# The next sequence's norm made in the second local phase, its head mixed with the last MLP

### What does this kernel compute?

```python
def layer(x, ...):                    # 2 layers in each local phase
    h = shift_token(x)                # channels 64..127 come from the token before
    q, k, v = split(h @ wqkv)         # 8 heads of 64
    q, k = l2norm(q) * qs, l2norm(k) * ksc
    q, k = rotary_xpos(q, k)
    o = local_attention(q, k, v)      # windows of 64: own and previous
    x = x + o @ wo
    h = norm(shift_token(x)) * lg + lb
    a, g = split(h @ w1 + b1)         # 341 each
    return x + (a * gelu(g)) @ w2 + b2

x = x + 0.5 * ffn(_layernorm(x))      # ffn: both layers
x = x + attention(_layernorm(x))      # 16 heads, causal, alibi
x = x + 0.5 * ffn(_layernorm(x))
```

### What was edited?

The loop body now begins at the first scores; norm and head of the first sequence stand ahead of the loop. The norm of the following sequence is computed in the second local phase into `z` (the space of the attention's `v`, free there): centring behind the phase's own norm, squares, variance, deviations and product within the head of its first layer. In the last layer the rounded input and its remainder are made from `z` in blocks 6 and 7 and within the MLP, and queries, keys, rotary and the transposes of block 0 are mixed with the MLP, as between two layers. The second half's down product and both residual sums come ahead of the loop's end. GpSimd copies `z` to `y` in the first layer of the next sequence and `xn` to `x` behind it. The last sequence does the same on an input of zeros, whose result is used by nothing. The core of the diff (ScalarE and VectorE ahead of the loop do the same head as TensorE there):

```diff
@@ gpsimd
+            def fresh_y(s):
+                pool.wait_ge(hl_done, s * (2 * LAYERS) * 3 + 3)
+                for b in range(2):
+                    pool.wait_ge(res_done, s * 4)
+                    product(y[:, half(b)], z[:, half(b)], ones[:, :]).then_inc(y_set, 1)
+
+            def fresh_x(s):
+                for b in range(2):
+                    pool.wait_ge(x_in, s * 16 + 16)
+                    pool.wait_ge(x_out, s * 16)
+                    product(x[:, half(b)], xn[:, half(b)], ones[:, :]).then_inc(x_ready, 1)
...
             with pool.Fori(0, SEQS) as s:
-                for b in range(2):
-                    pool.wait_ge(x_in, s * 16 + 16)
-                    pool.wait_ge(x_out, s * 16)
-                    product(x[:, half(b)], xn[:, half(b)], ones[:, :]).then_inc(x_ready, 1)
-                ffn(s, 0)
+                layer(s * (2 * LAYERS), range(3))
+                fresh_y(s)
+                layer(s * (2 * LAYERS), range(3, NB))
+                fresh_x(s)
+                layer(s * (2 * LAYERS) + 1)
                 attn(s)
-                ffn(s, 1)
+                for l in range(LAYERS):
+                    layer(s * (2 * LAYERS) + LAYERS + l)
+            layer(SEQS * 2 * LAYERS, range(2))
@@ tensor
+            def fresh_centre(s):
+                pe.wait_ge(x_in, s * 16 + 32)
+                for b in range(2):
+                    mm(psum[:, 4 + b, :], centre[:, :], xn[:, half(b)], start=True, stop=True).then_inc(cen_done, 1)
...
-                if below is None:
+                if below is None and not head:
                     queries_keys(0)
                     queries_keys(1)
                     turned(0)
+                    fresh_variance()
                     queries_keys(2)
+                    fresh_settled()
...
                 up(4)
                 if later is not None:
+                    if fresh:
+                        pe.wait_ge(ymlp_done[0], lay + 1)
                     later[2](0)
-                    later[0](2)
+                    if not fresh:
+                        later[0](2)
                 if entry is not None:
                     entry[1]()
                 up(5)
                 if entry is not None:
                     entry[2](lay)
-                if later is None:
+                if fresh:
+                    later[0](2)
+                if later is None or fresh:
                     down(1)
...
+            layernorm(0, xn, x_in, (16, 16))
+            queries_keys, _, turned = layer(0, 0, None)[0:3]
+            queries_keys(0)
+            queries_keys(1)
+            turned(0)
+            queries_keys(2)
             with pe.Fori(0, SEQS) as s:
-                layernorm(s * LNS, xn, x_in, (s * 16 + 16,) * 2)
+                def fresh_variance():
+                    for b in range(2):
+                        pe.wait_ge(lsq_done, (s * LNS + 3 + LAYERS) * 2 + b + 1)
+                        mm(psum[:, 6 + b, :], meanw[:, :], zsq[:, half(b)], start=True, stop=True).then_inc(var_done, 1)
+
+                def fresh_settled():
+                    pe.wait_ge(ln_done, (s * LNS + 3 + LAYERS) * 2 + 2)
+
                 at = attn(s)
                 ffn(s, 0, at)
                 at[-1]()
                 layernorm(s * LNS + 2 + LAYERS, x, att_done, [(s + 1) * (2 * APAIRS) + b - 1 for b in range(2)])
+                fresh_centre(s)
                 ffn(s, 1)
@@ scalar
                     squares(0)
+                    fresh_squares()
                     norms(0)
                     squares(1)
                     queries(0)
+                    fresh_deviations()
...
+                    if fresh and c in (NB - 2, NB - 1):
+                        for i in ((0, 1), (2,))[c - NB + 2]:
+                            later[0](i, z)
                     if c + 1 < NB:
                         queries(c + 1)
...
-                if later is not None:
+                if later is not None and not fresh:
                     later[0](0)
                     later[0](1)
                 deviations(1)
@@ vector
+                if below is None and not head:
+                    start(this, y)
+                    fresh_z()
...
                     if c == NB - 1:
                         scaled(0)
+                        if fresh is not None:
+                            later[0](0, z)
+                            later[0](1, z)
...
                 mlp_added(0)
-                if later is not None:
+                if fresh is not None:
+                    fresh(0)
+                    later[0](2, z)
+                elif later is not None:
                     later[0](0)
                     later[0](1)
...
-                if later is None:
+                if later is None or fresh is not None:
                     mlp_added(1)
+                if fresh is not None:
+                    fresh(1)
...
+                def fresh_z():
+                    for b in range(2):
+                        dve.wait_ge(rstd_done, (s * LNS + 3 + LAYERS) * 2 + b + 1)
+                        tt(z[:, half(b)], psum[:, 4 + b, :], rstd[:, b, :], ALU.mult).then_inc(ln_done, 1)
```

More of the change, by code:

```diff
@@ L135, in program @@
         x_out = sem("x_out")
+        y_set = sem("y_set")
         ones_set = sem("ones_set")
@@ L189, in lo @@
             return rows(1 - j)
+        z = v[:, 0, :, :].rearrange("p n d -> p (n d)")
+        zsq = v[:, 1, :, :].rearrange("p n d -> p (n d)")
         @block.sync
@@ L265, in product, with layer @@
                 return nc.gpsimd.tensor_tensor(to, a, b, ALU.mult)
-            def layer(lay, l):
+            def layer(lay, blocks=range(NB)):
                 n0 = lay * NB
@@ L282, in normalised @@
                     nc.gpsimd.tensor_tensor(heads, heads, by, ALU.mult).then_inc((rq_done, rk_done)[i], 1)
-                for n in range(NB):
+                for n in blocks:
                     rotated(n, 0)
@@ L288, in layer @@
                     normalised(n, 1)
-            def ffn(s, ph):
-                for l in range(LAYERS):
-                    layer(s * (2 * LAYERS) + ph * LAYERS + l, l)
+            def fresh_y(s):
[8 more added lines that the diff above has]
+                    product(x[:, half(b)], xn[:, half(b)], ones[:, :]).then_inc(x_ready, 1)
             def attn(s):
@@ L499, in layer, with blocks @@
                 return queries_keys, values, turned, scores, turned_probs, weighted, centred, variance, up, down
-            def blocks(this, lay, below, later, entry):
+            def blocks(this, lay, below, later, entry, head=False, fresh=False):
                 (queries_keys, values, turned, scores, turned_probs, weighted, centred, variance, up, down) = this
-                if below is None:
+                if below is None and not head:
                     queries_keys(0)
@@ L552, in blocks @@
                     entry[2](lay)
-                if later is None:
+                if fresh:
+                    later[0](2)
+                if later is None or fresh:
                     down(1)
             def ffn(s, ph, entry=None):
-                lay, ln = s * (2 * LAYERS) + ph * LAYERS, s * LNS + (1 if ph == 0 else 3 + LAYERS)
-                parts = [layer(lay + l, l, ln + l) for l in range(LAYERS)]
+                lay, ln = s * (2 * LAYERS) + ph * LAYERS, s * LNS + (1 if ph == 0 else 4 + LAYERS)
+                parts = [layer(lay + l, l, ln + l) for l in range(LAYERS)] + [layer(lay + LAYERS, 0, None)]
                 for l in range(LAYERS):
-                    blocks(parts[l], lay + l, parts[l - 1] if l else None, parts[l + 1] if l + 1 < LAYERS else None,
-                           entry if l + 1 == LAYERS else None)
+                    fresh = ph == 1 and l + 1 == LAYERS
+                    blocks(parts[l], lay + l, parts[l - 1] if l else None, parts[l + 1] if l + 1 < LAYERS or fresh else None,
+                           entry if l + 1 == LAYERS else None, ph == 0, fresh)
             def attn(s):
@@ L858, in layer, with rounded_h @@
                 n0 = lay * NB
-                def rounded_h(i):
+                def rounded_h(i, of=y):
                     t0, t1 = PIECES[i]
                     h0 = max(t0, 1)
-                    if i != 1:
+                    if of is y and i != 1:
                         act.wait_ge(ymlp_done[i // 2], lay)
-                    fn(hh[0:D, t0:t1], y[0:D, t0:t1], ACT.Copy)
-                    fn(hh[D:P, h0:t1], y[D:P, h0 - 1:t1 - 1], ACT.Copy).then_inc(hh_done, 1)
+                    if of is z:
+                        act.wait_ge(k_done, n0)
+                    fn(hh[0:D, t0:t1], of[0:D, t0:t1], ACT.Copy)
+                    fn(hh[D:P, h0:t1], of[D:P, h0 - 1:t1 - 1], ACT.Copy).then_inc(hh_done, 1)
                 def centred_squares(b):
@@ L922, in layer, with blocks @@
                 return rounded_h, squares, norms, queries, values, weights, turned, centred_squares, deviations, gelu
-            def blocks(this, first, later, entry):
```

(95 more changed lines are left out.)

### What did one profiled run look like?

One profiled execution on the slowest core, in us unless ns is written; L12 is line 12 of the kernel. 1 busy time (PEld: TensorE's weight loads), 2 busy tenths in 40 slices (PEclk: granted clock), 3 DMA queues, 4 the chain that ended last, 5 costly groups with the idle time before them and its releaser, 6 DMA issues. The chain is left out here.

```text
span 3082.8 us, 58621 instructions
## 1 busy us (share of the span) xinstructions
PE 2770.2 (90%) x19008; PEld 1657.4 (54%) x19136; DVE 2047.0 (66%) x4311; ACT 2006.0 (65%) x5037; POOL 1220.6 (40%) x1228
## 2 busy tenths in 40 slices
PE   6998999899799899988989989998998988999898
PEld 4664444466566444456656544445665654444565
DVE  7776666577676666657667666665767766665675
ACT  4775666577677566667767656666766766665675
POOL 3332555533332355553343235555324314555432
PEclk8999999899899999989999999999999999999899
DMA  3000111000000111000000011100001001110000
GB/s 111 1 1 20 37 36 34 2 1 2 32 1 1 33 36 35 23 2 1 1 33 1 1 36 37 36 19 2 1 1 33 1 1 36 37 36 20 1 1 8
DMA packets 41278, 58.28 MB, mean 19 GB/s; under 512 B 9169, under 2 KB 30289, under 8 KB 40785
## 3 DMA queue, kind: packets, MB, share of 16 engines
q1 hardware_dynamic: 41040, 55.21, 5.8%
HBM read 53.09 MB, written 2.10 MB: 18 GB/s over the span
## 5 line engine op out<-in xcount | busy, mean ns | idle before, releaser
L1022 ACT ACTIVATE aprobs<-psum,acol 128x512 f32<-128x512 f32 (+3 forms) x768 | 405.1, 577 | 387.6 <-PE psum L626 302.8
L313 POOL TENSOR_TENSOR acc<-acc,aprobs 128x512 f32<-128x512 f32 (+3 forms) x512 | 449.6, 900 | 295.4 <-ACT aprobs L1022 295.3
L1379 DVE CUSTOM_DVE_ANT_0 lsq<-psum,arow 128x512 f32<-128x512 f32 (+3 forms) x768 | 397.0, 554 | 239.7 <-PE psum L597 130.9
L273 POOL TENSOR_TENSOR rot<-rot,tsin 128x512 f32<-128x512 f32 x256 | 328.0, 1283 | 567.2 <-DVE tsin L1177 567.2
L914 ACT ACTIVATE psum<-psum,negm 128x128 f32<-128x128 f32 x1024 | 355.6, 360 | 61.4 <-DVE negm L1188 60.5
L282 POOL TENSOR_TENSOR rot<-rot,rn 128x512 f32<-128x512 f32 x256 | 262.1, 1045 | 256.5 <-ACT rn L899 256.1
L621 PE MATMUL psum<-aqq,akk 128*128 128x512 f32 (+3 forms) x768 | 323.7, 422 | 9.9 <-ACT aprobs L1022 5.1
L642 PE MATMUL psum<-aprobs,v 128*64 128x512 f32 (+3 forms) x1536 | 331.8, 510 | 0.0
L444 PE MATMUL psum<-pt,vw 64*128 64x128 f32 x2048 | 281.1, 283 | 22.0 <-ACT pt L919 22.0
L444 PEld LDWEIGHTS psum<-pt,vw 64*128 64x128 f32 x2048 | 244.5, 187 | 65.5 <-issue 40.2
L1188 DVE TENSOR_REDUCE negm<-psum 128x4 f32<-128x512 f32 x256 | 165.0, 686 | 158.6 <-PE psum L411 158.6
(11 more groups left out here) (142 smaller groups left out, 6050.7 us busy)
## 6 DMA issues: line engine op xcount, KB each, us to landing
arow<-a_rows SPq DMA_DIRECT2D x64, 512.0 KB, 4.8
awq<-a_proj SPq DMA_DIRECT2D x64, 64.5 KB, 1.9
xn<-xt SPq DMA_DIRECT2D x5, 512.0 KB, 3.3
tab<-tables SPq DMA_DIRECT2D x2, 1024.0 KB, 8.8
awv<-a_val SPq DMA_DIRECT2D x32, 64.0 KB, 3.8
abv<-a_bv SPq DMA_DIRECT2D x32, 64.0 KB, 3.8
awo<-a_out SPq DMA_DIRECT2D x32, 64.0 KB, 1.8
out<-x SPq DMA_DIRECT2D x4, 512.0 KB, 2.7
```

What stands on the lines that cost most here:

```text
L273: nc.gpsimd.tensor_tensor(r, r, tsin[:, i, :], ALU.add).then_inc((addq_done, addk_done)[i], 1)
L313: nc.gpsimd.tensor_tensor(to, to, new, ALU.add).then_inc(acc_done[j], 1)
L1022: fn(aprobs[:, c % 3, j, 0:qn], psum[:, 4 + j, 0:qn], ACT.Exp, bias=acol[:, q, j, kb:kb + 1], scale=D ** -0.5).then_inc(ap_done[j], 1)
L1379: last = nc.vector.tensor_tensor_reduce(junk[:, j, 0:kn], psum[:, bank + j, 0:kn], arow[:, j, k:k + kn], 1.0, -3e38, ALU.add, ALU.max, acc ...
```

### How fast was the old version?

| what | value |
|---|---|
| median of 3 runs | 3093.51 us (3093.16 to 3093.79) |
| the profiled execution's own time | 3084.65 us |
| its span | 3082.8 us |
| TensorE matmuls busy | 2770.2 us (90%) |
| VectorE busy | 2047.0 us (66%) |
| ScalarE busy | 2006.0 us (65%) |
| GpSimd busy | 1220.6 us (40%) |
| mean granted TensorE clock | 0.97 |

### What was predicted before the run?

The kernel was taken as bound around the change by a chain of waits, not TensorE's work. Terms: -63 (turns) + 11 (rounding) + 2 (early norm) + 2 (unused head) = -48 us, from 3093.5 to about 3045, range 3033 to 3057.

### Did it help?

The kernel now needs 1.2% less time.

| what | before | changed |
|---|---|---|
| median | 3093.34 us (4 runs, 3091.08 to 3093.79) | 3055.82 us (4 runs, 3048.74 to 3067.43) |
| ratio | | 0.9884 (0.985 to 0.9918) |
| ratio on a second chip | | 0.9891 (0.9872 to 0.991) |
| span of the profiled execution | 3082.8 us | 3046.9 us |
| mean granted clock | 0.970 | 0.978 |

The kernel became faster, by 36 us by the ratio (37.5 by the medians) where 48 were forecast. The two traces differ by 35.9 us, so the time can be followed stretch by stretch. Cut at the first product of each block's scores (the mask), they differ as follows.

What follows compares the result with a forecast made beforehand.

Steps and rivals of the forecast that it cites:

- the new turn: From the last MLP's second gate-and-up product to the next sequence's first scores: 26.5 us instead of 47.65.
- the price of rounding in the last blocks: Rounding the next input on ScalarE in the fourth layer's last two blocks: 2.7 us per sequence, 11 in all.
- The jump back: The loop's turn on TensorE between sequences: 1.24 us that remains with the change.
- An unused head for a fifth sequence: At the end, the last sequence pays 2 us for a head nobody uses, without a turn to save.
- The early norm: At the start of the second local phase, falls into waits: perhaps 0.5 us each, 2 us in all.
- -63 us: Turns between sequences: each of three saves 21 us, together 63.
- 3105 us of a slower outcome: Added work in second phase and MLP delays ScalarE and VectorE over 21 us per sequence: about 3105 us, chance 0.02.

### Why was the prediction right in direction and a quarter too high?

**Main cause of the gain.** The change takes the exposed chain between two sequences away. From the last block's first score product of one sequence to the first of the next it took 60.0, 59.8 and 60.5 us before, and 45.3, 41.9 and 45.4 with the change: 47.7 us in three turns. With the norm made early but the head left unmixed a turn took 54.1 us, so 6 us of a turn are the norm (centring, squares, variance, deviation), and 9 to 12 the mixing of rounding, queries, keys and rotary into the last MLP. The forecast read the new turn off the transition between two layers, where the same head was already mixed with an MLP, and put the stretch from the second half's gate product to the next scores at 26.5 us. It measured 27.9 in the turn with a full clock at the gate product and 27.6 with the widest piece of the next input rounded later, so this reading held within 1.5 us; it measured 29.4 in the other two turns.

**The step that failed: the price of rounding in the last blocks.** The forecast charged 2.7 us per sequence for ScalarE's extra work in blocks 6 and 7, 11 in all, as work that is added to the path, and had no term for the clock. (Its row of 0.64 us is one of two copies that the widest piece takes, 1.3 us together.) Where the clock stayed full the work cost less than charged: 1.1 us from block 6 to 7, and 1.1 more up to the second half's gate product. Most of the second part is a wait of TensorE for the turned probabilities, which grew from 1.38 to 2.22 us. But behind that longer wait the granted clock fell from 2.4 to 1.2 GHz in two of four sequences of one trace and three of four of another, right in the products of the second half, which are paced by TensorE; before the change it was full there (1.00 in all four sequences). A turn with the fall took 45.3 us, one without 41.9. With the rounding of the widest piece moved behind ScalarE's copies of the turned probabilities (3.3 us later, counted from the last block's mask), nothing else changed, the wait was 1.11 us, the clock stayed full behind it in all eight sequences of two traces, the turns took 39.4 to 41.1 us, and the kernel 3041.8 us, 1.5% under the one before. On another chip the two kernels stood at 3058.6 and 3044.2 us. The same 1.3 us of work on ScalarE put into the kernel before cost it 12.6 us in four sequences, with the clock falling in three of them. So this one placement cost roughly 10 us (the three turns together took 132.6 us, and 122.3 with the late rounding) and is most of the 12 us that were missing. The Trainium skill ("TensorE: Matmul & The Clock Gate", Part 1) says that the gate which follows the engine's activity passes half or all of the clock's pulses and nothing between. The trace agrees: a 128x512 pair of gate products takes 1.13 us or 2.08 us, and no trace here has a granted clock but 0.5 and 1.0.

**The jump back was counted for too little.** The forecast kept 1.24 us for the loop's turn on TensorE. That gap was there (0.8 to 1.2 us), but 1.7 to 2.1 us more came after 23 of the first score products, and block 0 behind a turn took 10.4 to 10.8 us where it took 8.7, 9.5 and 8.7 before. Before the change the jump stood ahead of the norm, with longer waits for other engines behind it (one of 3.98 us), which may have hidden the second gap; that was not tested. With the loop over sequences written out both gaps were gone, block 0 behind a turn took 8.4 us and a turn 1 us less. The Trainium skill ("Runtime: NRT & Kernel Launch", Instruction fetch mechanics) says that a taken branch breaks the sequential prefetch and can stall the engine for a fetch; the trace agrees, with 1.80 us inside the first 32 small products behind the jump, and none without it. In the whole time the 3 us per turn could not be shown: the written-out kernel was not measurably faster. Of the 5.9 us by which block 0 grew in four sequences, 1.1 are of the first one, which no jump precedes; there 2.3 us ran at half clock, and none before.

**The end was priced too low.** An unused head for a fifth sequence was to cost 2 us; from the last block's first score product to the end it took 45.4 us against 40.4, of which 1.1 are the rounding. With the late rounding it still took 44.3 to 44.8 us, and in a second trace of the changed kernel, with the fall of the clock behind the same wait, 49.4. Mixed work fills the waits of an MLP's tail but does not fit them entirely, and at the last sequence there is no turn to set it against.

**The early norm cost next to nothing.** The forecast charged 2 us. From the second phase's own centring product to the first scores, where the early centring and variance stand, it took 24.2 us against 24.0 to 24.1, some 0.6 us in all. Block 0 of the third layer took 8.4 us in all four sequences with the change, and 8.4, 9.5, 8.5 and 9.4 before: 2.3 us less. The two longer ones had 2.3 and 2.2 us at half clock, and none has any with the change. What spared them the fall was not tested.

**The sum, term by term.** The forecast was -63 us for the stretch from gate product to next scores in three turns; it measured -55.0. Against +11 for the rounding (block 6 to the second half's gate product, four sequences) stand +12.7. Of these 9.7 us too much, the two falls of the clock make 7: each cost about 2 us ahead of the gate product and 1.5 behind it. For the early norm, +2 was forecast and -2.3 measured, as counted by block 0 of the third layer; for the end behind the gate product, +2 and +3.9; for block 0 of the first layer nothing and +5.9; the rest is -1.1. 48 became 36. For its 3105 us of a slower outcome the forecast names no terms.

### What carries over to other kernels?

When work is moved into a place where another engine stands idle, look at what that engine must do next in its own order: here 1.3 us on ScalarE stood ahead of a gelu and two copies that TensorE waited for, while right behind these copies ScalarE itself waited 5.8 us in the kernel before. In this kernel a wait that grew by 0.84 us ahead of a stretch paced by TensorE was not priced by its length alone, so read the granted clock behind such a wait in several passes: here the fall came in some of them only. And expect the jump itself to show where a head is mixed across a loop's turn.

### What was unexpected of the hardware?

- A wait of 2.2 to 2.5 us of TensorE, in a stretch that is otherwise busy, was followed by a fall of the granted clock to half in 11 of 16 sequences (four traces); one of 1.1 to 1.4 us at the same place in none of 16 (four traces). These are not independent trials: three traces of the changed order fell alike in the first three sequences (first and third, not the second). Within one kernel a passage with a fall was 3.4 to 5.8 us longer than one without. At another gate product waits of 1.9 us were followed by 3.4 us at half clock in some passes too, at a cost of about 1.5 us. How long a wait may be at other places is not shown.
- After a jump back TensorE stood still not only ahead of the first instruction (0.8 to 1.2 us) but again after 23 small products, for 1.7 to 2.1 us in two traces of the changed kernel; ScalarE showed 2.58 to 2.70 us of issue at the same turns.
- The granted clock fell for 6.8 us behind the second of these gaps in one block 0 of each late-rounding trace, which then took 12.3 to 12.4 us instead of 10.2 to 10.7.
